# Histogram one-hots laid out in pairs of edges, a different order between layers, and a separate start for the first block, in a five-layer graph network on one core

## The edit

1. Histogram: the one-hots of an edge column lie with a stride of 2 elements, two columns interleaved (as the tables `lane_pairs` and `key_pairs` already are), where they had a stride of 42; the table of digits is 128 elements long, not 2688.
2. The factors of the last, 64 wide, chunk are loaded once into a tile of their own.
3. The chain of statistics: the first half is aggregated before the second half's last statistics, ScalarE adds epsilon itself within its square root, and scale and shift take fewer dependent steps.
4. ScalarE copies the first 128 nodes' raw features during the last chunks; when scale and shift are there it makes their high parts directly. `message` waits for the high parts first, and for the low parts only ahead of the matmuls that use them.
5. TensorE: `own(0)` runs after the first three messages, and the next layer's edge weights ahead of the last chunk's sums. The loops of the engines turn over elsewhere: VectorE begins the next layer (`begin`) before its loop ends.

```diff
@@ -118,8 +118,10 @@
         small = sb("small", [P, 24], f32)
         mv = sb("mv", [P, 4 * BLOCKS], f32)
         ln_sums = sb("ln_sums", [P, 3 * BLOCKS], f32)
-        lane_pairs = sb("lane_pairs", [P, 2 * P], f16)
-        key_pairs = sb("key_pairs", [P, 2 * KEYS], f16)
+        pair_rows = sb("pair_rows", [P, 2 * D], f16)
+        lane_pairs, key_pairs = pair_rows[:, 0:2 * P], pair_rows[:, 2 * P:2 * P + 2 * KEYS]
+
+        first_raw = pair_rows[:, :].bitcast(f32).rearrange("p (f n) -> p f n", f=HALVES)
...
         high_sign = sb("high_sign", [P, 1], f32)
+        tail_factor = sb("tail_factor", [P, TAIL_CH], f32)
+        eps_now = sb("eps_now", [P, 1], f32)
...
         lane_bc3 = lane_bc.rearrange("p (m t) -> p m t", t=TURN_EDGES)
-        oh_lo = early(EP, 2 * HCH * LO).rearrange("p (b v t) -> p b v t", b=2, v=LO)
-        oh_hi = early(EP + 2 * HCH * LO, 2 * HCH * HI).rearrange("p (b v t) -> p b v t", b=2, v=HI)
+
+        oh_lo = early(EP, 2 * HCH * LO).rearrange("p (b m v s) -> p b m v s", b=2, v=LO, s=2)
+        oh_hi = early(EP + 2 * HCH * LO, 2 * HCH * HI).rearrange("p (b m v s) -> p b m v s", b=2, v=HI, s=2)
         o = EP + 2 * HCH * (LO + HI)
-        digit_of = early(o, HCH * LO).rearrange("p (v t) -> p v t", v=LO)
-        o += HCH * LO
+        digit_of = early(o, 2 * LO).rearrange("p (v s) -> p v s", s=2)
+        o += 2 * LO
...
-                nc.gpsimd.iota(digit_of, [[1, LO], [0, HCH]], base=0, channel_multiplier=0,
+                nc.gpsimd.iota(digit_of, [[1, LO], [0, 2]], base=0, channel_multiplier=0,
...
@@ -399,8 +404,10 @@
 
                 def hist(t0, b):
                     for oh, digit, size in ((oh_lo, dst_lo, LO), (oh_hi, dst_hi, HI)):
-                        last = nc.vector.tensor_tensor(oh[:, b], digit_of[:, 0:size], digit[:, bass.ds(t0, HCH)]
-                                                       .unsqueeze(1).broadcast_to([P, size, HCH]), ALU.is_equal)
+                        own = digit[:, bass.ds(t0, HCH)].rearrange("p (m s) -> p m s", s=2)
+                        last = nc.vector.tensor_tensor(
+                            oh[:, b], digit_of[:, 0:size].unsqueeze(1).broadcast_to([P, HCH // 2, size, 2]),
+                            own.unsqueeze(2).broadcast_to([P, HCH // 2, size, 2]), ALU.is_equal)
                     last.then_inc(s_hist_oh, 1)
                 for b in range(2):
                     hist(b * HCH, b)
@@ -571,7 +578,7 @@
                     for b in range(2):
                         pe.wait_ge(s_hist_oh, 2 * k + b + 1)
                         for t in range(HCH):
-                            last = nc.tensor.matmul(banks[0][0:LO, 0:HI], oh_lo[:, b, :, t], oh_hi[:, b, :, t],
+                            last = nc.tensor.matmul(banks[0][0:LO, 0:HI], oh_lo[:, b, t // 2, :, t % 2], oh_hi[:, b, t // 2, :, t % 2],
                                                     start=False, stop=False)
                         last.then_inc(s_hist_mm, 1)
                 nc.tensor.matmul(banks[0][0:LO, 0:HI], zeros16[:, 0:LO], zeros16[:, 0:HI], start=False,
...
@@ -947,6 +955,9 @@
                 def weights_in(l):
                     sp.dma_start(staged, mlp_w[bass.ds(l, 1)].rearrange("l (k p) n -> p (l k) n", p=P)).then_inc(s_w, 16)
                 weights_in(0)
+                sp.dma_start(tail_factor[:, :], dst_factor_dram[LAST * CH:LAST * CH + TAIL_CH].partition_broadcast(P)).then_inc(s_tf, 16)
+                sp.wait_ge(s_tf, 16)
+
                 def factors_in(n, c):
                     sp.wait_ge(s_scaled[1], n + 1)
                     sp.dma_start(dst_factor[:, 0:width(c)], dst_factor_dram[bass.ds(c * CH, width(c))].partition_broadcast(P)
@@ -961,7 +972,6 @@
                         weights_in(l + 1)
                     with sp.Fori(1, LAST) as c:
                         factors_in(l * NCH + c, c)
-                    factors_in(l * NCH + LAST, LAST)
                 with sp.Fori(0, L - 1) as l:
                     layer(l, True)
                 layer(L - 1, False)
@@ -1030,14 +1040,16 @@
                         split_weights(0)
                 nc.vector.memset(parts(0, LAST, TAIL, TAIL_CH - TAIL), 0.0)
                 link(nc.vector.memset(parts(1, LAST, TAIL, TAIL_CH - TAIL), 0.0))
+                dve.sem_inc(s_hhi, NPC)
                 dve.sem_inc(s_norm, NPC)
 
                 dve.wait_ge(s_lnz, BLOCKS)
+                nc.vector.memset(eps_now[:, :], EPS)
                 nc.vector.memset(hs4[:, BLOCKS - 1], 0.0).then_inc(s_lnz, 1)
                 for h in range(2):
                     dve.sem_inc(s_scaled[h], 1)
                 base = steps[0]
-                CHAIN = 9
+                CHAIN = 7
 
                 def low_messages(l, i):
                     dve.wait_ge(s_hi, l * BLOCKS + i + 1)
@@ -1055,9 +1067,11 @@
                     g, at, n = PIECES[q]
                     if q >= 3:
                         dve.wait_ge(s_norm, l * NPC + q - 1)
+                    if q == 0:
+                        dve.wait_ge(s_first, l)
                     for f in range(HALVES):
-                        last = nc.vector.tensor_scalar(linear[g % 2][:, f, at:at + n],
-                                                       hT3[:, f, g * CH + at:g * CH + at + n], bn_scale[:, f:f + 1],
+                        raw = first_raw[:, f] if q == 0 else hT3[:, f, g * CH + at:g * CH + at + n]
+                        last = nc.vector.tensor_scalar(linear[g % 2][:, f, at:at + n], raw, bn_scale[:, f:f + 1],
                                                        bn_shift[:, f:f + 1], ALU.mult, ALU.add)
                     last.then_inc(s_linear, 1)
 
@@ -1065,20 +1079,23 @@
                     g, at, n = PIECES[q]
                     if q == 0:
                         dve.wait_ge(s_linear, (l - 1) * NPC + 2)
-                    dve.wait_ge(s_hhi, (l - 1) * NPC + q + 1)
+                    dve.wait_ge(s_hhi, l * NPC + q + 1)
                     nc.vector.scalar_tensor_tensor(parts(1, g, at, n), linear[g % 2][:, :, at:at + n], 0.0,
                                                    parts(0, g, at, n), ALU.max, ALU.subtract).then_inc(s_norm, 1)
 
+                def new_bias(l):
+                    nc.vector.tensor_copy(bias_now, aff[:, 0, bass.ds(l * HALVES, HALVES)])
+
+                def begin(l):
+                    dve.wait_ge(s_eww, l + 1)
+                    for q in range(2):
+                        affine(l, q)
+                    low_features(l, 0)
+                    low_features(l, 1)
+                    affine(l, 2)
+                    new_bias(l)
+
                 def layer(l, first, more):
-                    if not first:
-                        dve.wait_ge(s_eww, l + 1)
-                        for q in range(2):
-                            affine(l, q)
-                    nc.vector.tensor_copy(bias_now, aff[:, 0, bass.ds(l * HALVES, HALVES)])
-                    if not first:
-                        low_features(l, 0)
-                        low_features(l, 1)
-                        affine(l, 2)
                     for i in range(BLOCKS):
                         low_messages(l, i)
                         g = i // CB
@@ -1094,9 +1111,14 @@
                         w = width(c)
                         dve.wait_ge(s_sum[h], n + 1)
                         dve.wait_ge(s_relu, 2 * n + h + 1)
-                        if h == 0:
-                            dve.wait_ge(s_df, 16 * n + 16)
-                        nc.vector.tensor_tensor(summed[:, h, 0:w], banks[h][:, 0:w], dst_factor[:, 0:w],
+                        if w < CH:
+                            factor = tail_factor[:, 0:w]
+                            dve.wait_ge(s_tf, 16)
+                        else:
+                            factor = dst_factor[:, 0:w]
+                            if h == 0:
+                                dve.wait_ge(s_df, (l * LAST + c) * 16 + 16)
+                        nc.vector.tensor_tensor(summed[:, h, 0:w], banks[h][:, 0:w], factor,
                                                 ALU.mult).then_inc(s_scaled[h], 1)
                         dve.wait_ge(s_scaled[h], n + 2)
                         dve.wait_ge(s_own, tops)
@@ -1132,25 +1154,35 @@
                         count[0] += 1
                         ins.then_inc(s_chain, 1)
                         dve.wait_ge(s_chain, l * CHAIN + base + count[0])
-                    chunk_stats(n0 + LAST, LAST, 0, TAIL)
+                    chain(chunk_stats(n0 + LAST, LAST, 0, TAIL))
+                    nc.vector.memset(bn_shift, 0.0)
+                    nc.vector.bn_aggr(bn_mv[:, 0], stats4[:, 0].rearrange("p c s -> p (c s)"))
                     chain(chunk_stats(n0 + LAST, LAST, 1, TAIL))
-                    nc.vector.memset(bn_shift, 0.0)
-                    for f in range(HALVES):
-                        last = nc.vector.bn_aggr(bn_mv[:, f], stats4[:, f].rearrange("p c s -> p (c s)"))
-                    chain(last)
```

(106 more changed lines are left out.)

## What the kernel has to compute

```python
h = jnp.maximum(_layernorm(x, axis=-1), 0.0)
deg = jax.ops.segment_sum(jnp.ones((E,)), col, num_segments=n)
dinv = jnp.where(deg > 0, deg ** (-0.5), 0.0)
norm = dinv[row] * dinv[col]
for l in range(5):
    edge_fea = concat([edge_attr[:, 3:] @ ew1[l], edge_attr[:, 0:3] @ ew2[l]], axis=-1)
    agg = jax.ops.segment_sum(norm[:, None] * (h[row] + edge_fea), col, num_segments=n)
    h = jax.nn.relu(jnp.concatenate([h, agg], axis=1) @ mlp_w[l] + mlp_b[l])
    mu, var = h.mean(axis=0), h.var(axis=0)
    h = (h - mu) * jax.lax.rsqrt(var + BN_EPS) * bn_g[l] + bn_b[l]
    if l != 4:
        h = jax.nn.relu(h)
return x + h
```

## Where the time went without the edit

| what | value |
|---|---|
| time, median of three runs | 1174.79 us |
| profiled execution: its time, its span | 1178.15 us, 1176.4 us |
| busy in the span: TensorE, VectorE, ScalarE, GpSimd | 1043.6, 495.4, 271.6, 112.4 us |
| histogram matmuls (L574): number, first start, last start | 420, 16.9 us, 67.6 us |
| histogram one-hots (L402): number, median of one | 20, 1386 ns |
| last broadcast of the source lanes landed, about | 54.5 us |
| end of layer 2 (of 0 to 4): last matmul of its sums, of the edge weights, first of the next messages | 625.9, 626.9, 634.4 us |
| granted TensorE clock 628 to 629, 629 to 630, 630 to 634.4, 634.4 to 638.3, 640.3 to 641.3 us | 1.00, 0.85, 0.50, 0.50, 1.00 |
| after the last layer: last `sums` matmul, first affine, end | 1151.9, 1157.3, 1176.4 us |

### One profiled run, no edit

One profiled execution on the slowest core, in us unless ns is written; L12 is line 12 of the kernel. 1 busy time (PEld: TensorE's weight loads), 2 busy tenths in 40 slices (PEclk: granted clock), 3 DMA queues, 4 the chain that ended last, 5 costly groups with the idle time before them and its releaser, 6 DMA issues.

```text
span 1176.4 us, 17922 instructions
## 1 busy us (share of the span) xinstructions
PE 1043.6 (89%) x6780; PEld 604.2 (51%) x6780; DVE 495.4 (42%) x843; ACT 271.6 (23%) x569; POOL 112.4 (10%) x85
## 2 busy tenths in 40 slices
PE   4978865557999997999997999997999997999995
PEld 4977854444644444644444644444644444644444
DVE  6577897976321125521125521125521216511115
ACT  4400077876200013300013300013300003300002
POOL 4005067670000000000000000000000000000000
PEclk9999987997999998999998999998999998999997
DMA  7815020001000000000000000000000000000006
GB/s 273 358 24 43 21 30 9 10 1 45 1 9 18 9 9 11 18 15 11 9 9 10 18 16 10 9 9 10 18 18 9 9 9 10 0 18 9 9 9 219
DMA packets 38331, 39.81 MB, mean 34 GB/s; under 512 B 19541, under 2 KB 32753, under 8 KB 37408
## 3 DMA queue, kind: packets, MB, share of 16 engines
q1 hardware_dynamic: 37584, 37.18, 10.1%
q0 software_dynamic: 720, 2.29, 1.2%
HBM read 34.63 MB, written 4.84 MB: 34 GB/s over the span
## 4 chain that ended last, share of the span: by engine, by line
PE 70%; DVE 3%; DMA 1%; ACT 1%; issue 1%; DVEq 0%
PE bank L1306 46%; PE bank L1293 9%; PE bank L1275 8%; PE bank L1318 7%; DMA work<-dst_factor_dram 1%; DVE countsT L1166 1%; DVE work L1099 0%; DVE work L1059 0%; PE bank L1256 0%; ACT hs L1180 0%; ACT hT L1187 0%; DVE hT L1158 0%; DVE stats L1109 0%; DVE small L1139 0%; ACT hT L1216 0%
## 5 line engine op out<-in xcount | busy, mean ns | idle before, releaser
L1306 PE MATMUL bank<-countsT,hs 128*128 (+1 forms) x3000 | 559.1, 348 | 0.0
L1306 PEld LDWEIGHTS bank<-countsT,hs 128*128 128x128 f16 x3000 | 259.5, 98 | 295.0
L1099 DVE TENSOR_TENSOR work<-bank,work 128x512 f32<-128x512 f32 (+1 forms) x70 | 43.6, 623 | 466.9 <-PE bank L1306 448.7
L1216 ACT ACTIVATE hT<-work,small 128x512 f32 (+2 forms) x70 | 46.8, 668 | 610.3 <-DVE work L1104 610.3
L1275 PE MATMUL bank<-work,hT 128*128 128x256 f16 (+1 forms) x750 | 108.0, 286 | 29.0 <-DVE hT L1069 29.0
L1293 PE MATMUL bank<-countsT,hs 128*128 128x512 f16 x500 | 127.4, 380 | 0.0
L1275 PEld LDWEIGHTS bank<-work,hT 128*128 128x128 f16 (+1 forms) x750 | 75.6, 102 | 68.5 <-DVE hT L1069 32.5
L800 PE MATMUL bank<-hT 128*128 128x125 f16 x625 | 51.7, 243 | 45.2 <-DVE hT L737 31.1
L1045 DVE SCALAR_TENSOR_TENSOR hs<-bank,dcol,hs 128x256 f16<-128x256 f32 (+1 forms) x125 | 59.9, 482 | 69.2 <-ACT hs L1206 67.6
L1318 PE MATMUL bank<-hT,work 128*128 (+2 forms) x420 | 84.3, 352 | 0.0
L866 ACT CAST countsT<-bank 128x500 f16<-128x500 f32 (+1 forms) x157 | 78.6, 597 | 20.1 <-PE bank L800 19.9
(11 more groups left out here) (166 smaller groups left out, 576.8 us busy)
## 6 DMA issues: line engine op xcount, KB each, us to landing
countsT<-src_lane_dram SPq DMA_DIRECT2D x7, 1920.0 KB, 19.8
work<-dst_factor_dram SPq DMA_DIRECT2D x30, 256.0 KB, 3.2
hs<-in_x SPq DMA_DIRECT2D x1, 3072.0 KB
work<-in_L_gnn_mlp_w SPq DMA_DIRECT2D x5, 512.0 KB, 3.9
countsT<-in_x SPq DMA_DIRECT2D x4, 640.0 KB, 6.6
out<-countsT SPq DMA_DIRECT2D x4, 640.0 KB
edge_weight<-hT SPq DMA_DIRECT2D x7, 120.0 KB, 1.7
hT<-in_edge_attr SPq DMA_DIRECT2D x1, 826.9 KB
```

The lines of the kernel that those rows point to most:

```text
L1216: nc.scalar.activation(hT3[:, h, bass.ds(c * CH, width(c))], summed[:, h, 0:width(c)], ACT.Relu, bias=bias_now[:, h:h + 1]).then_inc(s_rel ...
L1306: last = nc.tensor.matmul(banks[h][:, 0:w], hs4[:, i, s, h * P:(h + 1) * P], countsT[:, bass.ds(c * CH + i * NP, w)], start=(i == 0 and s ...
```

## On the chip

New time over old: 0.9772, so faster.

The changed kernel takes 1148.66 us (median of four runs, 1148.51 to 1149.65), against 1175.76 us for the kernel before beside it: ratio 0.9772, 95% interval 0.9755 to 0.9789, so 26.8 us less. The span of the profiled execution fell from 1176.4 to 1147.1 us, by 29.3 us.

A forecast was written before the change was run, and what follows sets the result against it. TensorE was taken to set the pace in the layers except at their ends, and the histogram ahead of them. Gains of 16 (histogram), 16.5 (four layer ends) and 2.5 us sum to 35 us: 1140 us, range 1130 to 1150.

The forecast's parts named there:

- the layers and the output: Four layer ends at 4.1 us each, 16.5 us; the last layer's end 2 us and layer 0's start 0.5 us.
- what bounded the histogram: Histogram: TensorE takes 0.123 us a column and VectorE waits; neighbouring operands would cut 42 columns from 5.2 to 2.9 us.
- the histogram's term: Ahead of the layers: ten steps of about 3.0 us end near 44 us, not 60.6; 16 us counted.
- what ended earlier at a layer's end: Each of four layer ends: tail factors about 1.0 us, shorter chain about 0.9, the loop's turn 0.5.
- the start's gain: Each layer end: direct high parts start messages 1.4 us sooner, own(0) fills waits; 1.7 us counted, partly at clock 0.50.
- a clock that stays up: Layer ends: if TensorE's clock does not fall, another 5 us come on top of the 35 us.
- 0.5 us at layer 0's start: Start of layer 0: a gain of 0.5 us, part of the sum's last 2.5 us.
- 2 us in the output: The last layer's end: a gain of 2 us, part of the sum's last 2.5 us.
- The strongest way to a slower end: VectorE's compare loses its fast form, 5 us more; own(0) at half clock delays blocks: 1180 us; chance of slower 0.02.

## Afterwards

### Why the prediction's direction and range held and its terms did not

The forecast was 1140 us with a range of 1130 to 1150; measured were 1148.66 us. The cause of the gain is the histogram: with that part of the change alone the kernel took 0.9804 of the time before (0.9776 to 0.9833), 23 us of the 26.8 us. The forecast gave it 16 us and gave 19 us to the layers and the output, which brought 4 to 5. Two errors of opposite sign hid in a sum of 35, and that the time still fell inside the range, 1.3 us from its upper end, is partly luck.

**Right: what bounded the histogram.** In the kernel before, TensorE took 0.123 us for each column of 128 edges, and VectorE, which makes the one-hots, waited for it. With the elements of a one-hot 2 apart instead of 42, TensorE takes 0.058 us (42 matmuls in 2.44 us), and it waits for VectorE. That is even below the 0.070 us that the forecast took from matmuls of another stage. The granted clock was 1.00 in both. The Trainium skill, page "SBUF — State Buffer", section "Door 1: The DMA port swizzle", puts SBUF in 16-byte lines, with a penalty for each access that crosses to a new one; a step of 84 bytes does so at each element and a step of 4 bytes at every fourth. By that rule, the trace agrees: 0.123 against 0.058 us. Both operands got faster, the weight load from 218 to 157 ns and the matmul from 308 to 228 ns (medians of one); which of them sets the pace, and where between 2 and 42 elements the cost begins, no run here parts.

**Mis-sized: the histogram's term, 16 us forecast, 24 measured.** The bank with the counts was copied 22.3 us sooner, and layer 0's edge weights started 24.3 us sooner with the histogram's part alone and 24.2 us in the changed kernel. Three parts were missed. First, VectorE's one-hots in the pair layout cost what the old ones did, medians of 1388 and 1386 ns, so a step was 2.7 us and not 3.0: 3 us over ten steps. Second, VectorE begins them at 11.58 instead of 14.00 us. Its first integer operation took 2.58 us beside GpSimd's write of the old digit table of 2688 elements, and 0.41 us with the table of 128 (first two rows before, last two after):

```profile
3.30 3.55 POOL L284 IOTA countsT<- 128x2688 f16 x1
4.62 2.58 DVE L386 TENSOR_SCALAR countsT<-countsT 128x420 int32<-128x420 int32 x1 [2.80 <-DMA countsT<-in_src]
...
3.30 0.84 POOL L289 IOTA countsT<- 128x128 f16 x1
4.73 0.41 DVE L391 TENSOR_SCALAR countsT<-countsT 128x420 int32<-128x420 int32 x1 [2.91 <-DMA countsT<-in_src]
```

The slow one ended at 7.20 us, 0.35 us behind the table's end at 6.85. The Trainium skill, page "SBUF — State Buffer", section "Terms", says that VectorE and GpSimd share a port pair that one of them holds for a whole instruction, while the other is blocked; the two durations agree with that, though no run here parts the table from the layout. Third, VectorE then waited 4.25 us for the edge attributes to land at 57.4 us, a bound that the forecast had not seen, but TensorE's lookups had started at 53.20 us, and VectorE caught up: its idle time before the lookups' multiplications fell from 12.7 to 7.0 us. So the lead of 22.3 us grew there: VectorE took the last lookups' results at 117.1 instead of 141.3 us, 24.2 us sooner.

**Right: what ended earlier at a layer's end.** The forecast counted 1.0 us for the factors of the last, 64 wide, chunk (the tail), now loaded once, 1.4 us for the shorter chain of statistics and the loop's turn, and 1.4 us for ScalarE's direct start, which makes the first block's high parts from the raw features. Measured from layer 2 to layer 3, from the end of the last wide sums: the last scaling of the tail 0.85 us sooner (5.03 to 4.18 us), first use of the new scale another 1.0 us (9.46 to 7.61), first message another 1.0 us (11.45 to 8.54). Each was smaller than forecast; the means of four ends give 2.65 us together against 3.8.

**Wrong: that the start's gain would stay.** The forecast let the direct start and own(0), the first chunk's product of the nodes' own features, now run behind the first three messages, keep 1.7 us in spite of the low clock. It expected TensorE to idle about 3.6 us; it idled 4.3 to 4.6 us. Between the first message and the second chunk of sums the changed kernel is 1.35 us slower, 44.39 against 43.04 us. Two things make up nearly all of that:
- The clock, about 0.9 us. TensorE's granted clock is 0.50 (1.2 GHz) for 6.8 us at each layer end, in the changed kernel too. It falls 3.0 to 3.4 us after TensorE went idle, 1.2 to 1.4 us ahead of the first message, so 5.6 us of the stretch lie on work, where it was 3.8 us. Half of the difference is lost, an estimate of 0.9 us. With the first block's old start, 4.0 us lay on work, messages began 1.05 us later and the second chunk only 0.16 us later, so the direct start lost 0.9 of its 1.05 us.
- The move of own(0), 0.2 to 0.4 us. It no longer stands between the last block's matmuls and the next sums, which wait for VectorE to scale the bank: 0.81 us for what takes 0.35 us of matmuls, so 0.46 us lost (0.26 us in the first and the last layer). With own(0) alone put back behind the blocks, this time was 0.41 and 0.20 us shorter in the two ends with an equal stretch at half clock, and 0.24 us shorter in layer 0, where the clock was full in both. There it had filled nothing.

With TensorE kept busy by 30 matmuls of zeros in the gap, the clock stayed at 1.00 in two ends of four and those were 1.5 us shorter. For four ends that would be 6 us, an estimate, near the 5 us that the forecast set on a clock that stays up. The rest of what the low clock seems to cost is wait for the features' low 16-bit parts, which VectorE makes, and the low clock covers it.

**Wrong: 0.5 us at layer 0's start.** Its edge weights started at 260.81 us in the changed kernel and at 260.75 with the histogram's part alone, and the move of own(0) then made its block stage 0.2 us longer.

**Wrong: 2 us in the output.** The last affine did start 2.2 us sooner after the last wide sums (6.1 instead of 8.3 us). But the loads of `x` for the output start with the last sums and not with the statistics, and from their first issue to the end it took 24.5 us before and 24.2 us after. In the other four traces it took 24.3 to 24.7 us. The last store was issued 2.2 us sooner, and the end came 8.5 instead of 6.5 us behind it. The forecast counted the compute engines alone; the DMA engines were full from about 2 us after the first of these loads on. The rows are of the kernel before and of the changed one (stretch, its length, busy us and number on PE, PEld, DVE, ACT, POOL, then the granted clock, the DMA engines' busy share, which is the time of their packets and can come out above 1, and GB/s):

```profile
1154.00:1172.00 18.00, 9.85 (x50) 8.28 (x50) 14.37 (x46) 5.23 (x9) 0.00 (x0) 0.72 1.00 330
1125.00:1141.00 16.00, 9.32 (x50) 7.77 (x50) 13.01 (x38) 4.67 (x7) 0.00 (x0) 0.79 1.05 358
```

This points to the loads and stores as what bounds the output, and not to the affine; no run here moved them.

**The strongest way to a slower end did not come.** VectorE's compare stayed in its fast form on runs of two elements, 1388 against 1386 ns.

Still open: why the clock fell for 3.4 instead of 6.8 us in two of four ends of both the kernel with own(0) put back and the one with the gap filled. In these four ends it fell late, from 0.4 us ahead of the first message to 2.0 us behind it.

### What to carry to other kernels

For small matmuls look at the step between the operands' elements before you count columns: 420 matmuls of 49 columns cost 0.123 us each at a step of 42 elements and 0.058 us at a step of 2, and the producer paid nothing for the other layout. When you shorten a gap at whose end TensorE's clock is low, do not count the earlier start in full: here 1.05 us of it left 0.16 us. Check whether the gap becomes short enough for the clock to stay. When you move work into a wait, look at what it stood in front of: own(0) had hidden the scaling of a bank. And before you count an engine's gain ahead of an output, look at whether the DMA engines are full there.

### What the runs showed of the hardware that was not expected

- The stretches at clock 0.50 came in three lengths, 3.4, 6.8 and 10.2 us, in 22 of the 24 layer ends of six traces; in the other two, with the gap filled, there was none. One end of the kernel before had 10.2 us (629.7 to 640.0) and took 1.3 to 1.6 us longer than its other three; the kernel with the new histogram alone had two such ends and two of 6.8 us, which explains part of why its span fell by 21.3 us and not by the 24.3 us of the histogram. Such chance in single traces is as large as the terms argued over here.
- Beside GpSimd's write of a table that was not yet needed, VectorE's first operation took 2.58 instead of 0.41 us (see above).
